# Masked queries of all four heads taken from PSUM by ScalarE and VectorE

## The diff under test

The scaled and biased copy `qs` of the queries in SBUF is dropped. All four maskings read the product in PSUM; each is a multiply by `head` (now scaled) and an add of `b_head`, the masked bias. VectorE takes the rest of the values ahead of its queries; ScalarE takes its keys behind the second exponentials of the unit and behind VectorE's queries, and its own queries behind its keys. The slot of the projection is freed by ScalarE's queries.

```diff
...
         inv_w = sb("inv_w", [128, 128])
         group = sb("group", [128, 128])
         pick = sb("pick", [128, 4 * PAIRS * TOK], bf16)
-        head = sb("head", [2 * CA, HEADS])
+        head, b_head = sb("head", [2 * CA, HEADS]), sb("b_head", [2 * CA, HEADS])
         conv_w = sb("conv_w", [128, 9, 128], bf16)
         w_qk = sb("w_qk", [128, 128])
         w_v = sb("w_v", [128, 2 * CA])
...
 
         y = sb("y", [128, 2, 1024])
         o2 = y[:, 0, 0:PAIRS * 2 * CA]
-        qs = sb("qs", [2 * CA, PAIRS * TOK])
         vs = sb("vs", [128, 2, 2, 4 * 2 * CA], bf16)
         qm = sb("qm", [128, 2, PAIRS, HEADS * TOK])
         ks = sb("ks", [128, 2, PAIRS, 2 * TOK])
...
                         job("f2", 4 * hf + g - 1, act_z, 4 * hf + g, nxt)
                     if nxt and g == 2:
                         scores(0, 1)
-                        job("qkv", 1, dve_v, 2, 1)
+                        job("qkv", 1, act_qm, 2, 1)
                     if nxt and g == 4:
                         job("mt", 0, act_mt, 1, 1)
                         scores(1, 1)
...
                     if layer0:
                         input0(INPUT_AT[u])
                     if u + 2 < UNITS:
-                        job("qkv", u + 2, dve_v, u + 3)
+                        job("qkv", u + 2, act_qm, u + 3)
                     if u + 2 < UNITS:
                         job("mt", u + 1, act_mt, u + 2)
                     job("st", 2 * u + 1, act_exp, 2 * u + 2)
...
                 if layer0 and j >= 2:
                     rows(j - 2, 1)
             if layer0:
-                job("qkv", 0, dve_v, 1, 1)
+                job("qkv", 0, act_qm, 1, 1)
                 fwd(0, 1)
             return jobs
 
...
                             last = act(o, v[:, :, :, r, :], ACT.Copy)
                         last.then_inc(act_z.sem, 1)
                         if nxt and g == 2:
-                            queries_values(1, img, 1)
+                            values(1, img, 1)
                             keys(1, img, 1)
-                            queries(1, img)
+                            queries(1, img, 1)
                         if nxt and g == 4:
                             maxima(0, img, 1)
 
...
                     act(win.rearrange("p (n w k) -> p w n k", n=PAIRS, w=WIN),
                         cols.rearrange("p w (n k) -> p w n k", n=PAIRS), ACT.Copy).then_inc(act_win.sem, 1)
 
-                def queries_values(u, img, nxt):
+                def values(u, img, nxt):
 
                     eng.wait_ge(pe_qkv.sem, pe_qkv.now(img, u + 1))
-                    if u >= 1:
-
-                        eng.wait_ge(dve_qm.sem, dve_qm.now(img, u))
-                    p = slots.get("qkv", u, nxt)
-                    act(tokens(qs[:, :].rearrange("p (n t) -> p n t", n=PAIRS)), windows(p[0:64, 0:512]),
-                        ACT.Identity, bias=b_q[0:64, :], scale=HC ** -0.5)
                     if u >= 2:
                         for wait in placed((v_in[u % 2],), img, u - 2):
                             eng.wait_ge(*wait)
-                    act(vs[:, u % 2, 0, :], p[:, 512:768], ACT.Copy).then_inc(act_qv.sem, 1)
+                    act(vs[:, u % 2, 0, :], slots.get("qkv", u, nxt)[:, 512:768], ACT.Copy).then_inc(act_qv.sem, 1)
 
                 def keys(u, img, nxt):
                     if u >= 2:
                         eng.wait_ge(pe_st.sem, pe_st.now(img, 2 * u - 2))
+                    eng.wait_ge(dve_qm.sem, dve_qm.now(img, u + 1))
                     p = slots.get("qkv", u, nxt)
                     for s in range(2):
                         last = act(tokens(ks[s * CA:(s + 1) * CA, u % 2, :, s * TOK:(s + 1) * TOK]),
...
                                    bias=b_k[64 + s * CA:64 + (s + 1) * CA, :])
                     last.then_inc(act_k.sem, 1)
 
-                def queries(u, img):
-
-                    if u >= 2:
-                        eng.wait_ge(pe_st.sem, pe_st.now(img, 2 * u - 2))
-                    eng.wait_ge(act_qv.sem, act_qv.now(img, u + 1))
-                    q = qs[:, :].rearrange("p (n t) -> p n t", n=PAIRS)
+                def queries(u, img, nxt):
+
                     for h in range(2, HEADS):
-                        last = act(qm[0:64, u % 2, :, h * TOK:(h + 1) * TOK], q, ACT.Copy, scale=head[:, h:h + 1])
+                        last = act(tokens(qm[0:64, u % 2, :, h * TOK:(h + 1) * TOK]),
+                                   windows(slots.get("qkv", u, nxt)[0:64, 0:512]), ACT.Identity,
+                                   bias=b_head[:, h:h + 1], scale=head[:, h:h + 1])
                     last.then_inc(act_qm.sem, 1)
 
                 def maxima(u, img, nxt):
...
                         if layer0:
                             input0(INPUT_AT[u])
                         if u + 2 < UNITS:
-                            queries_values(u + 2, i, 0)
+                            values(u + 2, i, 0)
                         if u + 2 < UNITS:
                             maxima(u + 1, i, 0)
-                            keys(u + 2, i, 0)
                         exponentials(u, 1)
                         if u + 2 < UNITS:
-                            queries(u + 2, i)
+                            keys(u + 2, i, 0)
+                            queries(u + 2, i, 0)
                         if u + 2 == UNITS:
                             maxima(u + 1, i, 0)
                         if layer0:
...
                 if layer0:
                     window(0, n, 1)
                     window(1, n, 1)
-                    queries_values(0, n, 1)
+                    values(0, n, 1)
                     keys(0, n, 1)
-                    queries(0, n)
+                    queries(0, n, 1)
                     forward(0, n, 1)
 
             run(eng, program)
...
             eng.wait_ge(consts, 16 * LOADS)
 
             v.tensor_scalar(b_q[:, :], b_q[:, :], HC ** -0.5, None, ALU.mult).then_inc(setup_dve, 1)
+            eng.wait_ge(setup_dve, 2)
+            v.tensor_scalar(b_head[:, :], head[:, :], b_q[0:64, :], None, ALU.mult)
+            v.tensor_scalar(head[:, :], head[:, :], HC ** -0.5, None, ALU.mult)
             v.tensor_reduce(st[:, 1:2], taps_in, AX.XY, ALU.add, apply_absolute_value=True).then_inc(setup_dve, 1)
             eng.wait_ge(setup_pe, 1)
             v.tensor_scalar(conv_step[:, :], large[0][:, 0:1], 1.0 / (2 * 9 * C * C), 1.0 / LEVELS, ALU.mult, ALU.mult)\
...
 
                 def value_rest(u, img, nxt):
 
-                    eng.wait_ge(act_k.sem, act_k.now(img, u + 1))
+                    eng.wait_ge(act_qv.sem, act_qv.now(img, u + 1))
                     v.tensor_tensor(vs[:, u % 2, 1, :], slots.get("qkv", u, nxt)[:, 512:768], vs[:, u % 2, 0, :],
                                     ALU.subtract).then_inc(dve_v.sem, 1)
 
-                def queries(u, img):
+                def queries(u, img, nxt):
 
                     if u >= 2:
                         eng.wait_ge(pe_st.sem, pe_st.now(img, 2 * u - 2))
-                    eng.wait_ge(act_qv.sem, act_qv.now(img, u + 1))
-                    q = qs[:, :].rearrange("p (n t) -> p n t", n=PAIRS)
+                    eng.wait_ge(pe_qkv.sem, pe_qkv.now(img, u + 1))
                     for h in range(2):
-                        last = v.tensor_scalar(qm[0:64, u % 2, :, h * TOK:(h + 1) * TOK], q, head[:, h:h + 1], None,
-                                               ALU.mult)
+                        last = v.tensor_scalar(qm[0:64, u % 2, :, h * TOK:(h + 1) * TOK]
+                                               .rearrange("p n (w k) -> p n w k", w=WIN),
+                                               slots.get("qkv", u, nxt)[0:64, 0:512]
+                                               .rearrange("p (w n k) -> p n w k", w=WIN, n=PAIRS),
+                                               head[:, h:h + 1], b_head[:, h:h + 1], ALU.mult, ALU.add)
                     last.then_inc(dve_qm.sem, 1)
 
                 def normalise(u, s):
...
                         if u not in (MIDDLE, MIDDLE + 1):
                             spectrum(u // 8, u % 8, 1)
                         if u + 2 < UNITS:
-                            queries(u + 2, i)
                             value_rest(u + 2, i, 0)
+                            queries(u + 2, i, 0)
                         if layer0:
                             input0(INPUT_AT[u])
                             input0(INPUT_LATE_AT[u])
...
                         normal(j - 1)
                 if layer0:
                     for u in range(2):
-                        queries(u, n)
                         value_rest(u, n, 1)
+                        queries(u, n, 1)
                         row_max(u, n, 1)
                 if layer0:
                     assert step0.made == step0.per, ("dve_step0", step0.made)
```

## The program it belongs to

```python
def _local_mixer(x1, w_qkv, b_qkv, pos_emb):      # windows of 8 x 8 tokens, 4 heads of 8 channels
    ...
    qkv = jnp.einsum('bnc,dc->bnd', xw, w_qkv) + b_qkv
    q, k, v = jnp.split(qkv, 3, axis=-1)
    ...
    q = q * hc ** (-0.5)
    sim = jnp.einsum('bhic,bhjc->bhij', q, k) + pos_emb
    attn = jax.nn.softmax(sim, axis=-1)
    out = jnp.einsum('bhij,bhjc->bhic', attn, v)
    ...
...
x = x + _L0_conv_ref(_gn(x), L0_conv_W, L0_conv_b)
x = x + _L1_conv_ref(_gn(x), ...)                 # _local_mixer on 32 channels, a spectral mixer on 32
```

## Where the time went without the edit

| what | us |
|---|---|
| median of 3 runs (11697.0 to 11710.79) | 11709.56 |
| the profiled execution, its own time | 11702.29 |
| its span in the trace | 11700.5 |
| TensorE (PE) busy in the span | 9951.4 (85%) |
| VectorE (DVE) busy | 7831.4 (67%) |
| ScalarE (ACT) busy | 6977.5 (60%) |
| GpSimd (POOL) busy | 3146.6 (27%) |
| exponentials on ScalarE (line 1002), 1024 of mean 1.024 us | 1048.6 |

### Profiler output for the unedited kernel

The page is one execution under the profiler, slowest core; times in us unless marked ns, Lnnn a source line. Parts: engine busy times, 40 slices in busy tenths (PEclk is TensorE's granted clock), DMA queues, the critical chain, the costliest instruction groups (busy, mean ns, idle before and its releaser), DMA issues.

```text
span 11700.5 us, 233139 instructions
## 1 busy us (share of the span) xinstructions
PE 9951.4 (85%) x92418; PEld 7890.9 (67%) x92418; DVE 7831.4 (67%) x11209; ACT 6977.5 (60%) x9665; POOL 3146.6 (27%) x1551
## 2 busy tenths in 40 slices
PE   5888888888888888888888888888888888888887
PEld 4666666666666666666666666666666666666666
DVE  5676676676666766667667676676676766766665
ACT  4556665566655666556666556665566655666555
POOL 1223222232222322223223222232232222322223
PEclk9999999999999999999999999999999999999998
DMA  2101111111111111110111101111011111111100
GB/s 43 35 21 23 36 36 35 22 22 36 37 35 28 15 36 36 36 34 14 31 36 36 36 20 24 36 36 36 21 23 36 37 35 25 18 36 36 36 21 21
DMA packets 1695782, 354.78 MB, mean 30 GB/s; under 512 B 1626000, under 2 KB 1629072, under 8 KB 1694608
## 3 DMA queue, kind: packets, MB, share of 16 engines
q1 hardware_dynamic: 1620880, 204.15, 11.4%
q10 hardware_dynamic: 73728, 134.25, 3.0%
HBM read 136.87 MB, written 134.22 MB: 23 GB/s over the span
## 4 chain that ended last, share of the span: by engine, by line
issue 38%; PE 27%; POOL 13%; DVE 12%; ACT 9%; ACTq 1%; SPq 0%; POOLq 0%; DMA 0%; DVEq 0%
POOL pr L1436 7%; PE large L725 6%; PE large L799 4%; DVE qm L1280 2%; PE large L716 2%; PE large L672 2%; PE large L656 2%; PE large L652 1%; DVE g L1323 1%; PE large L729 1%; ACT ks L937 1%; ACT qm L949 1%; PE large L581 1%; PE large L591 1%; PE small L696 1%
## 5 line engine op out<-in xcount | busy, mean ns | idle before, releaser
L1436 POOL TENSOR_TENSOR pr<-pr 128x1024 bf16<-128x1024 f32 x1024 | 2017.0, 1970 | 6381.3 <-ACT pr L1002 6361.2
L725 PE MATMUL large<-qm,ks 128*128 128x256 f32 x8192 | 2887.8, 454 | 105.9 <-issue 98.9
L1002 ACT ACTIVATE pr<-large 128x1024 f32<-128x1024 f32 x1024 | 1048.6, 1024 | 1224.2 <-PE large L729 1211.7
L1263 DVE TENSOR_REDUCE mx<-large 128x16 f32<-128x1024 f32 x1024 | 1206.5, 1220 | 597.2 <-PE large L672 584.6
L672 PE MATMUL large<-ks,qm 128*128 128x128 bf16 x8192 | 738.7, 259 | 963.0 <-ACT qm L949 567.1
L725 PEld LDWEIGHTS large<-qm,ks 128*128 128x128 f32 x8192 | 1437.4, 220 | 124.2 <-issue 123.8
L1280 DVE TENSOR_SCALAR qm<-qs,head 64x512 f32<-64x512 f32 x1024 | 928.5, 945 | 763.7 <-PE large L729 475.2
L729 PEld LDWEIGHTS large<-mt,pick 128*128 128x128 bf16 x8192 | 870.0, 106 | 733.6 <-issue 175.5
L672 PEld LDWEIGHTS large<-ks,qm 128*128 128x128 bf16 x8192 | 639.6, 116 | 996.2 <-issue 994.7
L729 PE MATMUL large<-mt,pick 128*128 128x128 bf16 x8192 | 1211.3, 233 | 0.0
L570 PE MATMUL large<-qp,conv_w 128*128 128x512 bf16 x4608 | 1042.5, 380 | 14.7 <-DVE qp L1184 14.7
(11 more groups left out here) (138 smaller groups left out, 19075.3 us busy)
## 6 DMA issues: line engine op xcount, KB each, us to landing
gfo<-x SPq DMA_DIRECT2D x512, 256.0 KB, 4.0
out<-planes ACTq DMA_DIRECT2D x512, 256.0 KB, 2.2
vt<-vs SPq DMA_DIRECT2D x2048, 32.0 KB, 2.9
qm<-pos_t SPq DMA_DIRECT2D x16, 64.0 KB
ks<-c_eye SPq DMA_DIRECT2D x16, 32.0 KB
xt<-L_conv_W SPq DMA_DIRECT2D x2, 144.0 KB
dft_h<-c_dft_h SPq DMA_DIRECT2D x1, 128.0 KB
inv_h<-c_inv_h SPq DMA_DIRECT2D x1, 128.0 KB
```

The source lines that it names most:

```text
L725: nc.tensor.matmul(o, ks[:, u % 2, 4 * s + a, :], qm[:, u % 2, 4 * s + a, :], start=True, stop=False)
L1002: act(pr[:, s, :, :], slots.get("st", 2 * u + s)[:, :].rearrange("p (a n) -> p a n", a=4), ACT.Exp)\
L1263: v.tensor_reduce(mx[:, u % 2, s * 16:(s + 1) * 16], slots.get("sm", 2 * u + s, nxt)[:, :].rearrange("p (n j) -> p n j", j=TOK), AX.X, ALU ...
L1436: eng.tensor_tensor(w.bitcast(bf16)[:, 0::2], w, w.bitcast(bf16)[:, 1::2], ALU.subtract)\
```

## Forecast, written ahead of the run

TensorE, 85% busy, was the spine, idling before the scores until the last masked query was ready. Losses of 143 us and 308 us, 320 of the 451 kept after absorption, gave 12,030 us, range 11,850 to 12,250.

## Measured

Slower: a run takes 5.9% more time than it did.

The changed kernel took 12390.79 us (median, 12384.95 to 12401.28) beside 11703.28 us before: the ratio is 1.0594, 95% interval 1.0581 to 1.0607 (the two medians divided give 1.0587). It is slower by 688 us. The forecast was 12,030 us, at most 12,250: the direction was right, the size was half.

What follows compares the result with a forecast made beforehand.

Steps and rivals of the forecast that it cites:

- the copy which goes gives the path nothing: On ScalarE: dropping the 681 ns copy saves the path nothing, since it ran while ScalarE waited for the weights.
- a late VectorE now carries keys and ScalarE's queries: ScalarE's keys now wait for VectorE's queries, so VectorE's lateness carries keys and queries, some 2.75 us, behind it.
- VectorE's two maskings out of PSUM take about 1.3 us: VectorE's queries from PSUM: about 650 ns for 512 elements, 1.3 us for both, estimated from 1278 ns for 1024.
- 0.3 at the least and 0.6 in its sum: Loss in each of the 239 units ended by ScalarE's queries: 0.3 to 1.1 us, taken as about 0.6 us.
- the sum: Scores' delay over units: 143 us in 239 units plus 308 us in 176; 320 of the 451 us taken.
- 0.6 us to each of the 239 units: Units whose idle before the scores ended with ScalarE's masked queries: about 0.6 us later each, 143 us in all.
- 1.75 us to each of the 176: Units VectorE ended: 2.75 us less 0.4 (values done before) and about 0.6 (faster queries), 308 us in all.
- the 451 us: Both unit terms together, before part is absorbed because a later TensorE finds VectorE less late; 320 us was taken.
- the strongest way to a faster kernel: VectorE's queries lose slow executions (mean 945 ns falls by 300, 300 us in all), ending near 11,600 us; faster 8%.

## Review

### Why the prediction had the direction right and half of the size

The main cause of the loss is one wait: ScalarE's keys await VectorE's two masked queries, so keys and ScalarE's queries, 2.9 us, can start only when VectorE is done. With that wait alone moved from the keys to ScalarE's queries, the kernel took 11837.78 us instead of 12390.79, beside 11694.17 before: 553 of the 697 us. That the keys stand behind the second exponentials cost 93 us (with them put back ahead of the exponentials as well it took 11744.73). The remaining 51 us are left for the PSUM reads, the wait of ScalarE's queries that they need, the rest of the values done first and the slot freed by ScalarE's queries; no run parts these.

Averages over the 32 images, worked out from the traces: the scores' start and, in brackets, the end of VectorE's queries, in us after the second weights of the unit whose buffers they take. That unit is the one named.

| unit | before | changed | only the wait moved |
|---|---|---|---|
| 2 (VectorE ready) | 4.09 (1.00) | 4.76 (1.56) | 4.21 (1.56) |
| 4 | 4.25 (3.83) | 6.85 (3.65) | 4.90 (3.17) |
| 7 | 4.08 (1.18) | 6.30 (3.11) | 4.42 (2.65) |
| 9 (convolution) | 6.32 (5.85) | 10.16 (6.98) | 8.71 (6.97) |
| 10 (convolution) | 7.46 (6.78) | 4.98 (1.56) | 4.96 (1.69) |
| 12 (convolution) | 8.60 (8.01) | 9.78 (6.59) | 8.84 (7.10) |

Not every unit lost: in unit 10 the scores start 2.48 us sooner than before, because VectorE's queries end 5.22 us sooner.

**That the copy which goes gives the path nothing, as ScalarE was waiting anyway: held.** ScalarE lost 261 us of work and the keys gained no start from it; they moved from 0.04 us after the weights, in nearly every unit, to 1.66 or later. With the copy gone but ScalarE's order of before, and the wait at its queries, they started at 0.04 us.

**That a late VectorE now carries keys and ScalarE's queries, some 2.75 us, behind it: held.** In the changed kernel the scores start 3.2 us after VectorE's queries end in every row of the table but that of unit 10 (3.4). In the 176 units in which TensorE had waited for VectorE before, the scores stood 0.46 us behind VectorE's queries then and 3.23 us now, 2.77 us more.

**That VectorE's two maskings out of PSUM take about 1.3 us: too low.** It was half of the 1278 ns that a row of 1024 elements showed, for each; 512 took 796 ns in the mean, and both together 1.51 us where the timeline shows them. A unit in which VectorE is ready at once (2 in the table) lost 0.67 us, where the prediction had 0.3 at the least and 0.6 in its sum.

**The step that failed is the sum: both of its terms were mis-sized, and it stopped at the units.** It gave 0.6 us to each of the 239 units in which TensorE had waited for ScalarE's queries, and 1.75 us to each of the 176 in which it had waited for VectorE, and, since a later TensorE would find VectorE less late, took only 320 of the 451 us that this makes. How much later the scores start after the weights, worked out from the two traces:

| units, by what TensorE had waited for | forecast | measured |
|---|---|---|
| 239, ScalarE's queries | 0.6 us each, 143 us | 1.29 us each, 307 us |
| 176, VectorE | 1.75 us each, 308 us | 0.56 us each, 99 us |
| 33, neither | none | 0.80 us each, 26 us |

The scores of units 0 and 1 are made in the stretch behind unit 15 and are not in the table.

In the 239 units the sum took VectorE as nearly ready. Its queries ended 1.72 us after the weights in the mean before and 2.19 in the changed kernel. Before, 2.38 us still lay between that and the scores, so such a lateness was free; now the scores follow 3.19 us behind it. In the 176 units VectorE's queries ended 2.21 us sooner (3.73 us after the weights instead of 5.94), where the sum allowed 1.0: the two maskings took 1.52 us there instead of 2.89, 1.37 less and not 0.6, and began 0.84 us sooner. Of the 310 maskings that had taken more than 600 ns, 234 stood in these units, so a mean over all 1024 gave too little.

From the second weights of unit 0 to those of unit 15 an image took 268.44 us before and 283.01 after; 14.57 us times 32 is 466 us, of which the later scores make 433. That the 451 lie near it is luck: one term was less than half of what was measured, the other three times it. The stretch from there to the first unit of the next image, for which the sum had no term, grew from 92.68 to 99.82 us: 7.14 us times 32 is 228 us. With only the wait moved these two stretches were 270.95 and 94.10 us, so the wait made most of the loss in both.

One image in windows, before: from the second weights of unit 0 to those of unit 15, and on to the next image's (us, busy time of each engine, granted clock, DMA share, GB/s):

```profile
4524.09:4792.04 267.95, 233.26 (x2333) 184.81 (x2332) 201.32 (x284) 168.35 (x234) 95.66 (x46) 0.92 0.12 17
4792.04:4886.69 94.65, 78.29 (x556) 62.61 (x556) 43.15 (x67) 49.54 (x68) 3.79 (x2) 0.95 0.24 68
```

The same image and stretches in the changed kernel:

```profile
4788.81:5074.76 285.95, 235.36 (x2332) 186.67 (x2330) 194.30 (x283) 161.97 (x221) 92.80 (x46) 0.89 0.10 15
5074.76:5175.28 100.52, 82.07 (x558) 65.91 (x559) 44.67 (x68) 47.68 (x65) 3.80 (x3) 0.92 0.25 66
```

The second stretch pays in more than one place. Units 0 and 1 of the next image are projected there, between the pieces of its forward transform, and ScalarE copies the transform's rows only after keys and queries. In the changed kernel:

```profile
5137.38 1.51 DVE L1274 TENSOR_SCALAR qm<-large,head,b_head 64x512 f32<-64x512 f32 x2
...
5138.93 1.37 ACT L931 ACTIVATE ks<-large,b_k 32x512 f32<-32x512 f32 x2 [1.92 <-DVE qm L1274]
5140.33 1.44 ACT L939 ACTIVATE qm<-large,b_head,head 64x512 f32<-64x512 f32 x2
5141.67 1.92 ACT L861 ACTIVATE y<-large 128x1024 f32<-128x1024 f32 x2
...
5142.82 0.46 PE L601 MATMUL large<-dft_w_re,y 128*128 128x130 f32 x2 [1.04 <-ACT y L861]
```

TensorE's waits for those rows were 68.0 us before and 155.4 after, 87 us more, and 48.4 with only the wait moved. In the same stretch its waits for VectorE ahead of the inverse transform and of the transposes of the attention's output grew from 53 to 120 us (58 with only the wait moved). Of the 7.14 us an image, 2.32 are no wait but the same matmuls taking longer, at a lower granted clock, told below.

What the prediction named as the strongest way to a faster kernel, VectorE's maskings freed of their slow executions, is real: their mean fell from 945 to 796 ns (300 ns were forecast) and none lasted over 804 ns where the longest had been 2655. That gain shows where everything hangs on VectorE: with the copy in SBUF put back and the new order and its wait kept, the kernel took 12681.79 us, 291 more than the changed one. It is too small against the wait.

The Trainium skill, "PSUM — Partial Sum Buffer", section "PSUM bank collisions raise a hardware error", says that two engines must be ordered when they touch the same bank and the same quarter of 32 partitions, and need no order when they touch different quarters of a bank. The run with the wait moved agrees: keys on partitions 64 to 127 and VectorE's queries on 0 to 63 overlapped, the keys at 680 ns each as before.

### What to carry to other kernels

When a shared source replaces a copy, its readers on two engines may have to be ordered; put that wait at the instruction that needs it, not at the head of a group, for what stands behind it in program order waits too. To price a new wait, add everything behind it on that engine up to what the slowest engine waits for, in every stretch where the helper is called, the ends of the loop included. Price a gain in the units that its engine limits: a mean over all of them gave 0.6 us here where those units had 1.37. And an engine that vanishes from a "who released it" row may only have moved one link back along the chain.

### What the runs showed of the hardware

VectorE's masking of 64x512 f32 out of SBUF took 478 ns at the median and up to 2655 ns. None of the 625 that met no GpSimd instruction took more than 482 ns; the 399 that met one took 1681 ns in the mean. Out of PSUM a masking took 791 to 804 ns whatever GpSimd did: 795 ns in the mean for the 689 that met GpSimd, 797 for the others. In the kernel before, a slow pair beside GpSimd:

```profile
4736.18 2.39 POOL L1458 TENSOR_TENSOR planes<-planes 128x1040 f32<-128x1040 f32 x1 [1.83 <-DVE planes L1222]
...
4736.48 2.77 DVE L1280 TENSOR_SCALAR qm<-qs,head 64x512 f32<-64x512 f32 x2 [0.38 <-PE large L729]
```

This fits the Trainium skill, "SBUF — State Buffer", section "Who interferes with whom": a VectorE `tensor_scalar` in a two-port mode and GpSimd hold a shared pair of ports in turn, and the other one blocks. In the new order the faster median was worth less than the steady time: with the copy back the kernel took 291 us more. With ScalarE's order of before no gain showed: the kernel that reads PSUM took 51 us more than the one before, with the other parts of the change in it.

TensorE's clock also gave way. In the changed kernel the inverse transform at the end of an image, after waits of 1.59 and 1.23 us, ran at a granted clock of 0.52 for 3 us and then at 1.00 (about 1.2 and 2.4 GHz); before, the same matmuls, after waits of 1.39 and 1.43 us, ran at 1.00. Windows of the changed kernel, then of the one before:

```profile
5079.00:5082.00 3.00, 3.00 (x14) 3.00 (x15) 1.44 (x5) 0.00 (x0) 0.00 (x0) 0.52 0.00 0
5082.50:5086.00 3.50, 2.76 (x49) 2.65 (x48) 0.66 (x3) 0.00 (x0) 0.00 (x0) 1.00 0.00 0
```

```profile
4796.20:4799.80 3.60, 3.52 (x31) 3.52 (x32) 1.52 (x7) 0.00 (x0) 0.00 (x0) 1.00 0.00 0
```

TensorE's busy time is 113 us longer for the same matmuls, and the mean granted clock fell from 0.927 to 0.906. The inverse transform took 80 us more, the scores behind their longer waits 62 (the median matmul 308 ns instead of 219) and the second step of the forward transform 46; others took less. With the wait moved the mean granted clock was 0.915. What tells the two kernels apart at the inverse transform stays open: the waits just ahead are nearly the same.
